# Transposes of the totals and the shift side by side in group five, and two unread matmuls of the shift left out

**Profiler page.** The page is one execution under the profiler, slowest core; times in us unless marked ns, Lnnn a source line. Parts: engine busy times, 40 slices in busy tenths (PEclk is TensorE's granted clock), DMA queues, the critical chain, the costliest instruction groups (busy, mean ns, idle before and its releaser), DMA issues.

```text
span 683.5 us, 15478 instructions
## 1 busy us (share of the span) xinstructions
PE 654.7 (96%) x6119; PEld 448.6 (66%) x6119; DVE 512.8 (75%) x990; ACT 416.5 (61%) x793; POOL 56.6 (8%) x99
## 2 busy tenths in 40 slices
PE   6999998999999999998999999999999898899997
PEld 6888887755555555546666555555555565789997
DVE  4665653899999999805668999999995344677884
ACT  3423234188888898861333888888889343255662
POOL 3000000001000010000000010001000601200000
PEclk9999999999999999999997999999999999799999
DMA  7475668513243346492000334234210200205520
GB/s 223 175 257 196 227 208 289 113 47 87 56 93 78 65 94 156 108 257 47 0 1 1 78 65 94 65 77 94 54 43 2 93 0 1 93 1 184 177 99 16
DMA packets 40025, 68.58 MB, mean 100 GB/s; under 512 B 12176, under 2 KB 23064, under 8 KB 36888
## 3 DMA queue, kind: packets, MB, share of 16 engines
q1 hardware_dynamic: 39960, 67.68, 35.8%
HBM read 50.50 MB, written 17.04 MB: 99 GB/s over the span
## 4 chain that ended last, share of the span: by engine, by line
PE 88%; DVE 7%; ACT 2%; DMA 1%; issue 1%; SPq 0%; DVEq 0%
PE psum L1284 86%; DMA pbuf<-in_ctx 1%; PE psum L1312 1%; DVE stats L865 1%; DVE mx L987 1%; DVE rs L880 1%; DVE x L1068 0%; PE psum L1488 0%; DVE rs L883 0%; ACT qst L705 0%; PE psum L1347 0%; ACT pbuf L674 0%; DVE rs L1165 0%; DVE w_rows L1220 0%; ACT hT L618 0%
## 5 line engine op out<-in xcount | busy, mean ns | idle before, releaser
L987 DVE TENSOR_REDUCE mx<-psum 128x1 f32<-128x512 f32 x512 | 320.1, 683 | 19.1 <-PE psum L1284 16.3
L674 ACT ACTIVATE pbuf<-psum 128x512 f32<-128x512 f32 x512 | 274.0, 604 | 35.3 <-PE psum L1284 22.0
L1284 PEld LDWEIGHTS psum<-qst,kst 50*128 50x128 f32 x1024 | 137.1, 187 | 103.6 <-ACT pbuf L674 87.5
L1284 PE MATMUL psum<-kst,qst 50*128 50x256 f32 x1024 | 204.8, 313 | 0.2 <-ACT qst L705 0.2
L1284 PE MATMUL psum<-qst,kst 50*128 50x256 f32 x1024 | 195.1, 310 | 1.1 <-ACT pbuf L674 0.7
L1284 PE MATMUL psum<-pbuf,vst 128*17 128x256 f32 x2048 | 160.3, 386 | 0.0
L1284 PEld LDWEIGHTS psum<-kst,qst 50*128 50x128 f32 x1024 | 143.7, 189 | 1.2 <-ACT qst L705 0.4
L1284 PEld LDWEIGHTS psum<-pbuf,vst 128*17 128x17 f32 x2048 | 34.4, 95 | 34.9 <-issue 0.4
L1284 PE MATMUL psum<-to_stack 64*128 64x256 f32 (+2 forms) x242 | 54.3, 373 | 0.7 <-ACT qst L705 0.2
L1284 PEld LDWEIGHTS psum<-to_stack 64*128 64x128 f32 (+1 forms) x242 | 39.1, 205 | 10.0 <-issue 3.1
L567 POOL COPY vst<-values 128x512 f32<-128x512 f32 x32 | 19.6, 611 | 231.7 <-PE psum L1284 129.4
(11 more groups left out here) (215 smaller groups left out, 868.9 us busy)
## 6 DMA issues: line engine op xcount, KB each, us to landing
k_parts<-arena SPq DMA_DIRECT2D x16, 1024.0 KB, 5.0
kst<-k_parts SPq DMA_DIRECT2D x64, 256.0 KB, 4.5
kst<-k_parts SPq DMA_DIRECT2D x64, 128.0 KB, 4.5
pbuf<-in_ctx SPq DMA_DIRECT2D x8, 512.0 KB, 4.8
expert_raw<-in_L_ffn_gate_w SPq DMA_DIRECT2D x4, 512.0 KB, 4.0
expert_raw<-in_L_ffn_up_w SPq DMA_DIRECT2D x4, 512.0 KB, 4.8
expert_raw<-in_L_ffn_down_w SPq DMA_DIRECT2D x4, 512.0 KB, 5.8
pbuf<-in_L_ffn_gate_w SPq DMA_DIRECT2D x4, 512.0 KB, 3.7
```

The source lines that it names most:

```text
L674: nc.scalar.activation(pbuf[:, g % NBUF, n % 2 * BANK:(n % 2 + 1) * BANK], score_bank(g0, n), ACT.Exp, scale=SCALE).then_inc(probs, 1)
L987: nc.vector.tensor_reduce(mx[:, u % 2, k:k + 1], max_bank(g0, k), AX.X, ALU.max).then_inc(max_part, 1)
L1284: return nc.tensor.matmul(o, lhsT, rhs, start=start, stop=stop, **k)
```

**Old kernel.**

- median of 3 runs: 682.67 us (681.39 to 687.37)
- the profiled execution: 685.22 us, span 683.5 us
- mean granted TensorE clock: 0.978
- TensorE matmul busy: 654.7 us (96%)
- VectorE busy: 512.8 us (75%)
- ScalarE busy: 416.5 us (61%)
- GpSimd busy: 56.6 us (8%)

**Computes.**

```python
q = (query @ Wq).reshape(b, nq, H, HD).transpose(0, 2, 1, 3)
k = (key @ Wk).reshape(b, nk, H, HD).transpose(0, 2, 1, 3)
v = (value @ Wv).reshape(b, nk, H, HD).transpose(0, 2, 1, 3)
attn = jnp.einsum('bhqd,bhkd->bhqk', q, k) * SCALE
attn = jax.nn.softmax(attn, axis=-1)
x = jnp.einsum('bhqk,bhkd->bhqd', attn, v)
```

**Modification.** The shift for the next head is issued in group five in place of group four, and only for the lower half of the partitions (the rows of the upper half were computed and not read). The transposes of the totals are issued in group five in place of six, ahead of the shift, and no longer wait for the shift's copy. ScalarE copies the shift after exponential 12 in place of 11.

```diff
-                    if n == 11 and not (isinstance(it, int) and NBUF * it + u == H - 1):
+                    if n == 12 and not (isinstance(it, int) and NBUF * it + u == H - 1):
                         stack_shift(g0 + 1, 4 * it + u + 1)
...
-                for side in range(2):
-                    r = SIDE * side + SHIFT
-                    for t in range(TT):
-                        last = mm(psum[r:r + 2, head_bank(g0), T + t * P:T + (t + 1) * P], m12[:, head % 2, t, :], neg_ident[:])
+                for t in range(TT):
+                    last = mm(psum[SHIFT:LOW, head_bank(g0), T + t * P:T + (t + 1) * P], m12[:, head % 2, t, :], neg_ident[:])
                 last.then_inc(shift_ps, 1)
...
-                    if g == 4 and left >= 1:
-                        shift(layer, head + 1)
                     if head % HQ == 0 and head >= 1:
                         b = (H * layer + head) // HQ - 1
                         if g == 2:
                             totals(b)
-                        if g == 6:
-                            pe.wait_ge(shift_sb[0], H * layer + head + 2)
+                        if g == 5:
                             turn_totals(b)
+                    if g == 5 and left >= 1:
+                        shift(layer, head + 1)
```

**Predicted.** VectorE set the pace before, TensorE close behind; a TensorE stall recurring every head was to decide. 24 x 0.58 + 6 x 0.4 = 16 us, a little less for overlap, gave 697 us, between 688 and 704.

**Outcome.** The kernel now needs 3.8% more time.

The kernel after the change takes 710.76 us (median of 4 runs, 705.53 to 715.16) against 684.68 us for the kernel before (median of 4, 681.39 to 687.37). The ratio is 1.038, with a 95% interval of 1.0291 to 1.047: slower, and above the predicted range. The profiled execution took 710.63 us with a span of 708.9 us, 25.4 us more than the span before.

What follows compares the result with a forecast made beforehand.

Steps and rivals of the forecast that it cites:

- The chain from shift to score: Group six: the next head's first score waits for ScalarE's shift copy, then exponential 13; adds 0.78 us to TensorE's cycle.
- GpSimd's copy as a second way: Between shift and next head's score: GpSimd's second copy of the shift would hold the score nearly as long as exponential 13.
- When the score starts: Next head's first score, in group six: starts 2.50 us after group five's start, against 1.72 before; shift at about 1.12.
- The netting: Plain heads: of 0.78 us, group five starting 0.11 earlier and 0.05 to 0.1 slack against VectorE leave about 0.58.
- The heads with totals: Six heads where the transposes already made VectorE wait: 0.4 us each.
- The sum: All 30 heads of both attention layers: 24 x 0.58 + 6 x 0.4 = 16 us, a little less for overlapping stalls.
- The two matmuls left out: Two tiny matmuls of the shift removed per head: about 0.05 us of TensorE.
- The strongest other side: ScalarE's wait falls in slack, VectorE stays the bound, six heads regain its gap: about 680 us; within 1% had 0.13.

**Why the prediction was right in direction and too small in size.**

The main cause of the measured 26 us is the shift's new place: it reaches ScalarE a whole group later, and the next head's first score, in group six, then has to wait for ScalarE's copy and exponential 13 one after the other, or for GpSimd's copy, which takes nearly as long. With the shift moved alone, and nothing else of the change, the kernel was slower by a ratio of 1.0357. With the rest of the change (the transposes kept one wait) and the shift left where it was, the ratio was 0.995. With the whole change, ScalarE's copy put behind exponential 13 and the wait for GpSimd's copy put at the second score in place of the first, it was 1.0002.

The forecast was 697 us, 14 us more than before; 26 us came. The chain that it named is the one that the runs show. What failed is the step from the delay of that chain to the price of a head, 0.58 us in place of 0.84.

- *The chain from shift to score.* The prediction said that the score would wait for the copy and then for exponential 13, and it did: the kernel after shows the copy at 228.36, exponential 13 at 228.75 and the score at 229.49. From copy to score that is 1.13 us, where 1.10 had been put together from the trace before. ScalarE ran exponential 13 behind a copy that had stood waiting for 1.17 us, 0.39 us behind the copy's start, though in the records the matmuls of its scores had ended by 227.32. The Trainium skill (PSUM — Partial Sum Buffer, section Engine vs sequencer instructions) states that the queues of ScalarE, VectorE and GpSimd are strictly first in, first out; this trace agrees for ScalarE.
- *GpSimd's copy as a second way.* It was said to hold the score nearly as long, and did: with ScalarE's copy moved behind exponential 13 the score came 1.00 us behind the copy's start in place of 1.13, and the head fell only from 11.04 to 10.91 us.
- *When the score starts.* It was put at 2.50 us after the start of group five and came at 2.67 (226.82 to 229.49), 0.95 later than before and not 0.78. Of the 0.17, 0.11 arose ahead of the shift, which started at 1.23 and not 1.12: the group itself ran 0.78 us to its product (226.82 to 227.60), where the head read before had 0.67 (238.04 to 238.71). Between shift and copy, and between copy and score, another 0.03 arose each. The trace puts down no wait for the 0.11. That TensorE waited there for a bank of VectorE's is likely: with three banks, the second maximum of group five goes where VectorE finished reading at about 227.05 (the first of five maxima that ran from 226.43 on in 3.08 us), and its matmul started at 227.17. It was not tried.
- *The netting, the step that failed.* Of the 0.78 us the prediction kept 0.58 for a plain head: 0.11 were to come back as the shift left group four, and 0.05 to 0.1 were to vanish in TensorE's slack against VectorE. From product to product of TensorE, for groups five and six, the kernel before shows

```profile
237.37 0.63 PE L1284 MATMUL psum<-pbuf,vst 128*17 128x256 f32 x8
...
238.71 0.63 PE L1284 MATMUL psum<-pbuf,vst 128*17 128x256 f32 x8
...
240.20 0.63 PE L1284 MATMUL psum<-pbuf,vst 128*17 128x256 f32 x8
```

and the kernel after

```profile
226.26 0.63 PE L1284 MATMUL psum<-pbuf,vst 128*17 128x256 f32 x8
...
227.60 0.63 PE L1284 MATMUL psum<-pbuf,vst 128*17 128x256 f32 x8
...
229.92 0.63 PE L1284 MATMUL psum<-pbuf,vst 128*17 128x256 f32 x8
```

The first distance, which held the shift before and does not after, is 1.34 us in both: the 0.11 came back and were lost again in group five. The second went from 1.49 to 2.32, and that is the price of a head. The slack did not show: 0.95 less 0.11 are 0.84, and a plain head grew by 0.83 to 0.85. It had been the remainder of a rough sum, eight groups of 1.22 us and two small terms, against 10.21; the six other groups of a plain head before take 1.22 to 1.24 us each, and with 1.34 and 1.49 they fill the 10.21. The Trainium skill (Perfetto Trace Analysis, section Optimization Strategy) advises to find the gaps between slices on the engine that limits and what blocks it; VectorE's gaps of 0.52 and 0.33 us in this trace add up to the same 0.85.
- *The heads with totals.* They were put at 0.4 us, because VectorE waited there already. Four heads, with one set of totals and its transposes, went from 41.89 us (185.51 to 227.40) to 45.22 (195.04 to 240.26): 3.33 us, 0.83 each, so they pay like the others.
- *The sum.* It was 16 us, cut to 14 because stalls might overlap. Of the 11 us that it lacked, about 6 belong to the 24 plain heads, between 2 and 3 to the six heads with totals, and 2 to that cut: in the 26 heads that were measured nothing was saved by overlap.
- *The two matmuls left out.* They were put at 0.05 us per head. With the shift in group four, the next group starts 0.67 us after the product's start with four of them (226.62 to 227.29, the kernel before) and 0.66 with two (216.46 to 217.12, the rest of the change without the shift's move): 0.01 us.
- *The strongest other side*, that the wait falls in slack and the joined transposes and shift gain a little, ending at about 680 us, did not come. The transposes in group five and the two matmuls out, without the shift's move, did go from 41.89 to 41.53 us in four heads.

Still open: with the whole change and both ways from shift to score shortened, a head is 0.10 us longer than before. There, too, group five takes 1.33 us from product to product without the shift (216.34 to 217.67), so it is likely the same loss as the 0.11 above. The ratio of 1.0002 (0.9948 to 1.0055) can't tell it from nothing.

**What to carry to other kernels.**

When a small producer moves later, count to the first consumer through every engine between, in their order of issue, and count every way: here one way of copy and exponential and one of two copies were nearly equal, and shortening one won 0.13 us of 0.85. And where two engines are nearly level, do not subtract a slack that is the small remainder of a rounded sum: read it off the trace group by group first. Here the 0.05 to 0.1 us taken off for it were not there, and the stall lengthened every head in full, with three banks between TensorE and VectorE.

**What was not expected of the hardware.**

Halving the shift's matmuls from four to two took 0.01 us from the distance between the groups around them; the records of the four last 0.29 us together and those of the two 0.28. The shift costs about 0.1 us (0.66 with two against 0.56 from product to next group without a shift, 227.96 to 228.52 before), with two matmuls nearly the same as with four.
